# Nine edge biases as nine fp32 matmuls, and a new order of moments, squares, turns and casts

## What was changed

The biases at the nine places: before, nine fp32 matmuls with a shifted column of `pb_at` as weights gather the bias of every tap in a row of its own (128 moving columns each), ScalarE and VectorE split the rows into fp16 parts, and a small fp16 matmul sums them by place. Now VectorE multiplies the table of places by the bias once, and nine fp32 matmuls take the turned weights of a tap as stationary operand and the nine columns of the table as moving one, summed in PSUM. Besides, the orders on all engines change: the first moments stand after block (2, 8), the turns of (3, 2) to (3, 4) one block later, and the turn of (3, 2) waits for the moments; the squares of tile 2, the bias of the GELU, the second moments, and the last GELU of batch 0 stand earlier; one transfer waits for the one before it.

```diff
@@ -83,21 +83,18 @@
     return arg.reshape(P, -1), part
 
 
-EDGE_HI, EDGE_LO = 0, 32
-KE = EDGE_LO + TAPS
 EDGE_W = 9
 
 
 def edge_table():
 
-    t = np.zeros((P, EDGE_W), np.float32)
+    t = np.zeros((TAPS, EDGE_W), np.float32)
     for tap in range(TAPS):
         dr, dc = tap // 3 - 1, tap % 3 - 1
-        for place in range(9):
+        for place in range(EDGE_W):
             h, w = (0, 1, PATCH - 1)[place // 3] + dr, (0, 1, PATCH - 1)[place % 3] + dc
-            for row in (EDGE_HI + tap, EDGE_LO + tap):
-                t[row, place] = DS * (0 <= h < PATCH and 0 <= w < PATCH)
-    return t
+            t[tap, place] = DS * (0 <= h < PATCH and 0 <= w < PATCH)
+    return np.broadcast_to(t.reshape(1, -1), (P, TAPS * EDGE_W))
 
 
 def constants():
@@ -121,7 +118,7 @@
 
 TABLES = P + 3
 CONST_W = TABLES + NA * (NRW + 1) + NJ * (NCW + 1) + NA + NJ + CH
-LATER = GR * PATCH + 2 * P + 1 + EDGE_W
+LATER = GR * PATCH + 2 * P + 1 + TAPS * EDGE_W
 POOL_PRODUCTS = 4
 
 
@@ -149,9 +146,7 @@
         pwc = sb("pwc", [P, P + 1])
         dwc = sb("dwc", [P, TAPS + 1])
         cvb = sb("cvb", [P, 1])
-        edge = sb("edge", [P, EDGE_W + 1], F16)
-        edge_w = sb("edge_w", [P, P], F16)
-        pb_at = sb("pb_at", [P, 2 * EDGE_LO + 2 * TAPS - 1])
+        pb_at = sb("pb_at", [P, TAPS * EDGE_W])
         cv_t = sb("cv_t", [P, 2, TAPS, P], F16)
         small = sb("small", [P, 576])
 
@@ -208,7 +203,7 @@
         waste = cst[:, TABLES:TABLES + GR * PATCH]
         AROW = TABLES + GR * PATCH
         arow, pws = cst[:, AROW:AROW + P], cst[:, AROW + P:AROW + 2 * P + 1]
-        edge_in = cst[:, AROW + 2 * P + 1:AROW + 2 * P + 1 + EDGE_W]
+        edge_in = cst[:, AROW + 2 * P + 1:AROW + 2 * P + 1 + TAPS * EDGE_W]
         assert AROW >= CONST_W
 
 
@@ -232,7 +227,7 @@
         NR = [r[1] - r[0] for r in ROWS]
         bank_gy = bank_tr[2]
         bank_mom = [bank_tr[2][:, 0:PB * MOM], bank_out[0][:, GR * PATCH:GR * PATCH + PB * MOM]]
-        bank_edge, bank_all = bank_tr[0][0:KE, P:2 * P], bank_tr[0][:, 2 * P:2 * P + EDGE_W]
+        bank_all = bank_tr[0][:, 2 * P:2 * P + EDGE_W]
 
         scratch = nc.dram_tensor("scratch", [2, P], F32, kind="Internal").ap()
 
@@ -299,9 +294,9 @@
 
 
         TURNS_AFTER = {(1, 10): [(2, 0), (2, 1), (2, 2)], (1, 14): [(2, 3)], (2, 2): [(2, 4)],
-                       (2, 5): [(3, 0), (3, 1)], (2, 9): [(3, 2)], (2, 10): [(3, 3)], (2, 11): [(3, 4)]}
+                       (2, 5): [(3, 0), (3, 1)], (2, 10): [(3, 2)], (2, 11): [(3, 3)], (2, 12): [(3, 4)]}
         TURN_WEIGHTS, FUSE_WEIGHTS = (3, 3), (3, 9)
-        MOMENTS, MOMENTS_IN = (2, 10), (0, 3)
+        MOMENTS, MOMENTS_IN = (2, 8), (0, 3)
 
         HI_AFTER = {4: [(0, 1)], 6: [(0, 2)], 8: [(0, 3)], 9: [(1, 0)], 11: [(1, 1), (1, 2)],
                     15: [(1, 3)], 16: [(1, 4)]}
@@ -446,6 +441,8 @@
                     if b >= 2:
 
                         sp.wait_ge((tpad_left, tpad_right)[t % 2], b - 1)
+                    if t % 2 and b % PB:
+                        sp.wait_ge(ht_right[b - 1], 32)
                     for n in range(2):
                         subbands_move(sp, b, t, n)
 
@@ -488,7 +485,7 @@
                          cv_w.rearrange("o i h w -> o (i h w)")).then_inc(w_in, 16)
             sp.dma_start(cvb[:, :], cv_b.rearrange("(o a) -> o a", a=1)).then_inc(w_in, 16)
 
-            sp.dma_start(edge_in, const[:, CONST_W + P:CONST_W + P + EDGE_W]).then_inc(edge_row, 16)
+            sp.dma_start(edge_in, const[:, CONST_W + P:CONST_W + P + TAPS * EDGE_W]).then_inc(edge_row, 16)
             sp.wait_ge(sd_out, 1)
             sp.dma_start(scratch[0, :].rearrange("(p a) -> p a", a=1), sd).then_inc(sd_dram, 16)
             sp.wait_ge(sd_dram, 16)
@@ -863,11 +860,11 @@
                                ACT.Copy).then_inc(mid_done, 1)
             clip_low(3, 0)
             normalise_subbands(1)
+            squares(2, 0)
+            squares(2, 1)
             clip_low(3, 1)
             for m, taps in enumerate(W_BANKS):
                 act.wait_ge(fused_done, m + 1)
-                if m == 0:
-                    act.activation(edge_w[0:KE, :], bank_edge, ACT.Copy)
                 act.activation(cv_t[:, 0, taps[0]:taps[-1] + 1, :].rearrange("p t o -> p (t o)"),
                                bank_tr[m][:, 0:len(taps) * P], ACT.Copy).then_inc(w_hi_done, 1)
             clip_low(3, 2)
@@ -876,9 +873,7 @@
             clip_low(3, 4)
             depth_hi(0, [2])
             tap0(1)
-            squares(2, 0)
             gelu_back(0, range(1))
-            squares(2, 1)
             squares(3, 0)
             gelu_back(0, range(1, 2))
             squares(3, 1)
@@ -886,8 +881,9 @@
             act.wait_ge(mom_done, 2)
             act.activation(rmom, bank_mom[1], ACT.Copy).then_inc(mom_copied, 1)
             gelu_back(0, range(3, NG - 1))
-            depth_hi(1)
+            depth_hi(1, [0])
             gelu_back(0, range(NG - 1, NG))
+            depth_hi(1, [1, 2])
             tap0(2)
             gelu_back(1, range(NG - 1))
             depth_hi(2, range(PARTS - 1))
@@ -941,6 +937,8 @@
                     pe.wait_ge(xh_pool, 2)
                 if turned_before(at):
                     pe.wait_ge(xt_lo_done, turned_before(at))
+                if (t, m) == (3, 2):
+                    pe.wait_ge(var2, 1)
                 for s, n in enumerate(bank_chunks(m)):
                     a, j = n // NJ, n % NJ
                     last = pe.transpose(bank_tr[TR_BANK[at]][:, P * s:P * (s + 1)],
@@ -954,7 +952,7 @@
                 pe.wait_ge(negm_done, q + 1)
                 pe.wait_ge(spread_done, PB)
                 if q == 0:
-                    pe.wait_ge(xt_lo_done, 3 * TB + 3)
+                    pe.wait_ge(xt_lo_done, 3 * TB)
                 for b in range(PB):
                     last = pe.matmul(bank_mom[q][:, MOM * b:MOM * (b + 1)], spread[:, P * b:P * (b + 1)],
                                      mom[:, MOM * q:MOM * (q + 1)], start=True, stop=True, skip_group_check=True)
@@ -1014,10 +1012,11 @@
             def fused_weights():
 
                 pe.wait_ge(mid_done, len(W_BANKS))
+                pe.wait_ge(edge_ready, 1)
                 for t in range(TAPS):
-                    pe.matmul(bank_edge, pb_at[:, EDGE_LO + TAPS - 1 - t:2 * EDGE_LO + 2 * TAPS - 1 - t],
-                              cv_mid[:, P * t:P * (t + 1)], start=(t == 0), stop=(t == TAPS - 1),
-                              skip_group_check=True)
+                    last = pe.matmul(bank_all, cv_mid[:, P * t:P * (t + 1)], pb_at[:, EDGE_W * t:EDGE_W * (t + 1)],
+                                     start=(t == 0), stop=(t == TAPS - 1), skip_group_check=True)
+                last.then_inc(all_done, 1)
                 for m, taps in enumerate(W_BANKS):
                     pe.matmul(bank_tr[m][:, 0:len(taps) * P], pws[:, 0:P], cv_mid[:, P * taps[0]:P * (taps[-1] + 1)],
                               start=True, stop=True, skip_group_check=True).then_inc(fused_done, 1)
@@ -1088,13 +1087,6 @@
                     if (t, n) == FUSE_WEIGHTS:
                         fused_weights()
 
-            def edge_sums():
-
-                pe.wait_ge(w_lo_done, len(W_BANKS))
-                pe.wait_ge(edge_ready, 1)
-                pe.matmul(bank_all, edge_w[0:KE, :], edge[0:KE, 0:EDGE_W], start=True, stop=True,
-                          skip_group_check=True).then_inc(all_done, 1)
-
             def convolve(b):
 
                 for g, (r0, r1) in enumerate(GROUPS):
@@ -1110,7 +1102,7 @@
                     o = bank_out[n % 2][:, 0:(r1 - r0) * PATCH].rearrange("p (r c) -> p r c", c=PATCH)
                     for ws, us in ((0, 0), (1, 0), (0, 1)):
                         if n == 0 and ws:
-                            edge_sums()
+                            pe.wait_ge(w_lo_done, len(W_BANKS))
                         if us and (b, g) == MOMENTS_IN:
                             pe.wait_ge(gelu_done, n)
                             moments(1)
@@ -1232,11 +1224,10 @@
                 largest(so, pws, AX.X).then_inc(so_out, 1)
                 dve.wait_ge(so_out, 1)
                 link(dve.reciprocal(ro, so))
-                for at in (EDGE_LO + TAPS - 1, 2 * EDGE_LO + TAPS - 1):
-                    dve.tensor_scalar(pb_at[:, at:at + 1], pwc[:, P:P + 1], ro, None, ALU.mult)
+                link(dve.tensor_scalar(pws[:, P:P + 1], pwc[:, P:P + 1], ro, None, ALU.mult))
                 dve.tensor_scalar(pws[:, 0:P], pws[:, 0:P], ro, None, ALU.mult).then_inc(wn_done, 1)
                 dve.wait_ge(edge_row, 16)
-                dve.tensor_copy(edge[:, 0:EDGE_W], edge_in).then_inc(edge_ready, 1)
+                dve.tensor_scalar(pb_at[:, :], edge_in, pws[:, P:P + 1], None, ALU.mult).then_inc(edge_ready, 1)
 
             def full_scales():
 
@@ -1253,9 +1244,6 @@
                 for m, taps in enumerate(W_BANKS):
                     dve.wait_ge(w_hi_done, m + 1)
```

(16 more changed lines are left out.)

## What the kernel has to compute

```
x = x + splat(gn(x))          # per 48x48 patch: out = clip(sum_p color_p * opacity_p * kernel_p, 0, 1)
y = gn(x)                     # GroupNorm over each of the 32 channels
t = haar_dwt(y)               # 4 x 32 x 96 x 96 -> 4 x 128 x 48 x 48
t = depthwise3x3(t) + dw_b
t = conv1x1(t) + pw_b
t = conv3x3(t) + cv_b         # zero padding: at the border fewer taps see pw_b
x = x + haar_idwt(gelu(t))
```

## Baseline

| | |
|---|---|
| time, median of three | 225.0 us |
| the profiled execution's own time | 226.4 us |
| its span | 224.6 us |
| TensorE matmul busy | 197.1 us (88%) |
| VectorE busy | 187.8 us (84%) |
| ScalarE busy | 118.7 us (53%) |
| GpSimd busy | 114.9 us (51%) |
| VectorE, scales of the weights (`full_scales`, L1244 to L1246) | from 74.34 to 77.46 us |
| VectorE, first image moments (L1290 to L1295) | from 79.56 to 80.60 us |
| VectorE, remainder of the border weights (L1257) | 0.28 us |
| chain that ended last, its last long piece | TensorE L1124 from 165.78 us, 52.04 us |

### Its profile

One profiled execution on the slowest core, in us unless ns is written; L12 is line 12 of the kernel. 1 busy time (PEld: TensorE's weight loads), 2 busy tenths in 40 slices (PEclk: granted clock), 3 DMA queues, 4 the chain that ended last, 5 costly groups with the idle time before them and its releaser, 6 DMA issues.

```text
span 224.6 us, 3449 instructions
## 1 busy us (share of the span) xinstructions
PE 197.1 (88%) x1329; PEld 127.6 (57%) x1329; DVE 187.8 (84%) x240; ACT 118.7 (53%) x225; POOL 114.9 (51%) x82
## 2 busy tenths in 40 slices
PE   1005999899999999999996999999969999999991
PEld 1003788678888888877643455444534445544460
DVE  2987959994989966999999999599997999715864
ACT  2485679613778649233669853862268222732230
POOL 0498979954250054000019996619995999015000
PEclk9999999999999999999999999999999999999999
DMA  6999700000007630000000299999638694993476
GB/s 146 224 247 210 179 3 0 0 3 12 4 18 207 114 96 3 0 3 0 0 0 4 25 231 194 240 182 224 141 93 183 161 196 81 209 171 83 105 184 158
DMA packets 12036, 24.34 MB, mean 108 GB/s; under 512 B 5602, under 2 KB 6772, under 8 KB 10996
## 3 DMA queue, kind: packets, MB, share of 16 engines
q1 hardware_dynamic: 8756, 19.48, 39.4%
q10 hardware_dynamic: 3264, 4.65, 9.4%
HBM read 5.84 MB, written 4.72 MB: 47 GB/s over the span
## 4 chain that ended last, share of the span: by engine, by line
PE 47%; DVE 37%; DMA 4%; ACT 3%; POOL 2%; issue 2%; SPq 2%; DVEq 0%; ACTq 0%; POOLq 0%
PE psum L1124 23%; PE psum L978 21%; DVE psum L1299 18%; DVE acc L1299 10%; DMA x_sb<-in_x_dram 4%; PE psum L946 3%; DVE x_sb L1204 2%; DVE xt_u L1322 2%; SPq L436 1%; DVE x_sb L1365 1%; DVE small L1159 1%; DVE ht L1184 1%; DVE xt_u L1193 1%; ACT kt L799 1%; ACT xt_u L779 1%
## 5 line engine op out<-in xcount | busy, mean ns | idle before, releaser
L1124 PE MATMUL psum<-xt_u,cv_t 128*128 128x480 f16 (+1 forms) x540 | 104.6, 356 | 3.4 <-ACT kt L799 1.7
L1124 PEld LDWEIGHTS psum<-xt_u,cv_t 128*128 128x128 f16 x540 | 52.5, 98 | 54.6 <-issue 2.8
L978 PE MATMUL psum<-kt,xt_u 128*128 128x280 f16 (+13 forms) x648 | 75.7, 276 | 1.1 <-ACT r_sb L728 0.7
L978 PEld LDWEIGHTS psum<-kt,xt_u 128*128 128x128 f16 x648 | 60.1, 99 | 15.2 <-DVE xt_u L1193 1.7
L1299 DVE SCALAR_TENSOR_TENSOR psum<-xh_t,dwc,psum 128x768 f32<-128x768 f32 (+1 forms) x36 | 64.8, 1820 | 3.3 <-ACT psum L768 2.6
L799 ACT ACTIVATE kt<-psum,small 128x10 f32<-128x10 f32 (+7 forms) x78 | 28.3, 450 | 34.3 <-PE psum L1124 34.3
L1299 DVE SCALAR_TENSOR_TENSOR acc<-xh_t,dwc,acc 128x768 f32<-128x768 f32 (+1 forms) x12 | 21.8, 1836 | 3.1 <-ACT acc L768 2.9
L728 ACT ACTIVATE r_sb<-psum,small 128x480 f32<-128x480 f32 (+1 forms) x20 | 12.1, 640 | 18.2 <-PE psum L978 18.2
L382 POOL TENSOR_TENSOR r_sb<-x_sb 128x1152 f32<-128x1152 f32 x2 | 5.3, 2642 | 30.4 <-DVE x_sb L1204 30.4
L608 POOL TENSOR_TENSOR hp<-kt 128x1152 f32<-128x1152 f32 x3 | 9.1, 3020 | 18.1 <-DMA kt<-kt 18.1
L708 ACT ACTIVATE xt_u<-psum 128x512 f16<-128x512 f32 (+1 forms) x20 | 11.0, 550 | 10.1 <-PE psum L946 9.9
(11 more groups left out here) (134 smaller groups left out, 205.7 us busy)
## 6 DMA issues: line engine op xcount, KB each, us to landing
ht<-hp SPq DMA_DIRECT2D x16, 288.0 KB, 5.2
kt<-kt ACTq DMA_DIRECT2D x12, 288.0 KB, 5.4
r_sb<-x_sb SPq DMA_DIRECT2D x12, 288.0 KB, 7.5
out_dram<-r_sb SPq DMA_DIRECT2D x12, 288.0 KB, 4.2
x_sb<-in_x_dram SPq DMA_DIRECT2D x4, 576.0 KB, 14.1
x_sb<-in_x_dram SPq DMA_DIRECT2D x4, 288.0 KB, 5.7
x_sb<-in_x_dram SPq DMA_DIRECT2D x4, 192.0 KB, 7.9
cvw<-in_L_conv_cv_w_dram SPq DMA_DIRECT2D x1, 576.0 KB, 16.6
```

Source lines behind the costliest of these rows:

```text
L978: last = pe.matmul(o[:, lo - r0:hi - r0, c0:c1], xt[:, xs, t % 2, n, :], src[:, lo - ROWS[a][0]:hi - ROWS[a][0], :], start=(first and (xs, ...
L1124: last = pe.matmul(o[:, h0 - r0:h1 - r0, c0:c1], cv_t[:, ws, t, :], u[:, b % 2, us, h0 + dr:h1 + dr, c0 + dc:c1 + dc], start=(t == TAP_ORD ...
```

## Measured

The kernel now needs 1.6% more time.

The changed kernel took 229.03 us (median of four, 228.22 to 230.11), the kernel before 224.97 us beside it: a ratio of 1.0163, 95% interval 1.0125 to 1.0201. It is slower by 4.1 us.

The account below looks back on a forecast made before the run. TensorE and VectorE run almost without a gap; whichever is late for batch 2 sets the end. The vanished GELU wait mostly pays the 2.2 us stall, and batch 2 starts about 1.4 us earlier: 223.6 us, range 222.3 to 224.9.

Parts of the forecast that it names:

- a gain of 1.4 us: TensorE at batch 2: arrives 0.3 us later, but finds its input there and starts about 1.4 us earlier than 165.78 us.
- The second image moments ahead of tap 7: VectorE, batch 1: one of three order changes that together start tap 0 of batch 2 about 2 us sooner.
- VectorE's chain was not shortened by about 2.1 us: VectorE's chain was to end about 2.1 us earlier, since tap 0 of batch 2 starts about 2 us sooner.
- The wait of a turn for the first moments: TensorE at (3, 2): ready at about 78.2 us, moments done at 80.4 us, so a new stall of 2.2 us.
- The GELU wait: TensorE's 1.7 us wait for the first GELU vanishes with early squares and biases, paying for most of the 2.2 us stall.
- Tap 0 of batch 2 about 2 us sooner: Batch 2: earlier last GELU of batch 0, earlier second moments and transfer served first start tap 0 about 2 us sooner.
- Serving that transfer first: Batch 2's transfer served first: one of three order changes that together start its tap 0 about 2 us sooner.
- The matmuls: TensorE's nine bias matmuls: no gain in themselves, 2.2 to 2.6 us where the old ones took 2.16 us.
- The rival named for the slower side: Stall delays tile 3's turns, casts hold up batch 0's normalisation 1.2 us: 226.2 us; slower by over 1% had chance 0.07.

Follow-up runs that it names:

- the second moments rewritten: Changed kernel with the second moments' three short instructions reading two SBUF tensors written as six reading one tensor and a scalar per partition: 229.91 us, ratio 1.0176.

## Looking back

### Why the prediction was wrong

The forecast was a gain of 1.4 us; the change lost 4.1 us. The main cause: the second image moments were moved ahead of tap 7 of batch 1, to where GpSimd still makes its sums. With this order alone in the kernel before, the time rose from 225.2 to 228.1 us; with it alone taken out of the changed kernel, it fell from 229.0 to 225.2 us. Point by point:

- **"The second image moments ahead of tap 7" as a gain.** This step failed. The forecast put no cost on the new place and had no wait before batch 1. In the old place GpSimd's sums had ended, and the six short instructions took 1.0 us. In the new place they take 3.3 us (132.29 to 135.59), since two of them end only when GpSimd's sums end, and all of it stands ahead of batch 1's first cast, whereas before that cast did not wait for them at all. So of the 3.3 us on its way 1.0 us is the order by itself and 2.3 us the waiting for GpSimd. The cast started at 139.21 us, 23.1 us after tap 1 of batch 1 began (116.11 us), in place of 19.9 us (116.99 to 136.90). So VectorE's chain was not shortened by about 2.1 us; batch 1's input came 3.2 us later in the chain, and TensorE stood for 3.27 us at a point where it had not waited.
  The Trainium skill, SBUF — State Buffer, "Who interferes with whom", says that a VectorE instruction with two SBUF inputs contends with a GpSimd instruction that reads SBUF, and that whichever comes second blocks until the other ends. The trace of the changed kernel agrees for the two instructions with two SBUF inputs that ran beside the sums (0.56 and 2.03 us): they end within 0.02 us of GpSimd's end.
- **The granted clock.** The forecast had no term for it. After TensorE's wait of 3.27 us it fell to 0.66 in the mean of five microseconds, which costs 1.5 to 1.7 us. It is the smaller part of the loss, and it goes with the wait: in all four traces with 2.87 us or more before batch 1 (2.87, 2.88, 3.27 and 5.03 us) the clock fell around the end of the wait, and it did not where 1.81 us or nothing was waited there.
- **The wait of a turn for the first moments.** Forecast 2.2 us, measured 2.40 us. That most of it is paid for elsewhere held for the median. Without this wait the changed kernel still took 228.5 us, as the time went into the wait before batch 1 (5.03 us); and with the second moments in their old place it took 225.2 us with the wait (beside 225.2 us for the kernel before) and 225.0 us without it (beside 225.5 us), no sure difference. The GELU wait did vanish, but that alone is no gain: without the wait of the turn and with both moments in their old places, 1.81 us are waited before batch 1 instead. And 2.4 us without work can cost the clock: with the second moments back, one trace shows it fall after this wait, and that execution took 227.3 us where the median was 225.2 us.
- **Tap 0 of batch 2 about 2 us sooner.** This step failed too, and apart from the first. In the changed kernel tap 0 started at 143.82 us, 143.90 us before. With both moments back in their old places, ScalarE had its GELU behind it and still waited 2.12 us, for the right half of batch 2, whose normalisation started 6.2 us after the sums ended; it was 5.6 us before (136.09 to 141.70 us). Serving that transfer first did not bring it sooner. From the start of the moments to tap 1 of batch 2 went 8.00 us (135.41 to 143.41) in place of 8.15 us (136.78 to 144.93): 0.15 us of the 2 us. So even without the moved moments the forecast gain of 1.4 us is not there, and 225.0 beside 225.5 us is no sure difference.
- **The matmuls.** Forecast as no gain, 2.2 to 2.6 us for 2.16 us; they took 2.15 us, and alone they left the time at 225.1 us beside 225.2 us. This held.

The rival named for the slower side (226.2 us, as the delayed turns hold up batch 0's normalisation by 1.2 us and tap 0 of batch 2 is not sooner) did not happen in its first half: tap 0 of batch 0 started at 84.83 us, 85.19 us before. Its second half came true, for the other reason just told.

### What to carry to other kernels

Before moving a short VectorE instruction, look at what GpSimd does at the new place: an instruction of 0.16 us on the chain can take as long as GpSimd's instruction beside it, 2.0 us here. Price a moved step by the neighbour's timeline, not by its old duration, and see whose input it now stands in front of. A gain from freeing one engine counts only if the next input is there: follow the transfer to its landing as well.

### What was not expected of the hardware

A tensor_scalar of 128x2 fp32, SBUF to SBUF with constants, lasted 1.51 us, until GpSimd's sum ended, as the two-input forms do. The same line took 0.17 us at the first moments, where GpSimd had no sums, and one-column tensor_scalar instructions with a scalar for each partition, in the microsecond ahead of it and beside the same sums, took 0.17 us each. The Trainium skill, SBUF — State Buffer, "Who interferes with whom", says that `tensor_scalar` can enter modes that take the shared ports; that the two-column instruction was in such a mode is not shown by the trace, only that it waited.

TensorE's clock fell in two traces after an idle time of 2.39 us (the second moments put back, and the second moments rewritten; 0.83 over 80 to 90 us in both), and not in a third, the changed kernel's, after 2.40 us in the same place. The changed kernel's times fall into two pairs: 228.2 and 228.3 us at a mean granted clock of 0.99, and 229.8 and 230.1 us at 0.982. The one trace at 0.983 with the same two waits (the moments rewritten) shows two falls. The slower pair may have had two as well, but this is not shown: there is no trace of either, and the trace with the first moments and turns put back has a mean of 0.983 with one fall, a longer one.
